# Reordering the beginning of the attention stage of a four-layer Metaformer kernel

## The chip, the cores and the metric

The kernel runs on one core of a Trainium2 chip, as one program. The metric is the device time of one execution in microseconds (us), from the median of three runs. The core has engines with instruction streams of their own, which wait for one another through semaphores: TensorE (PE; its weight loads are listed as PEld), VectorE (DVE), ScalarE (ACT), GpSimd (POOL) and SyncE (SP), which issues DMAs.

## The reference, cut to what matters

Four layers run on four images of 64 x 64 pixels with 64 channels (4096 tokens an image). Each layer normalises, mixes tokens in a way of its own, normalises again and runs a mixture of experts. Only the token mixer of the last layer is touched here: attention in which keys and values are the same projection and the query is the normalised input.

```python
x = x + attention(_ln_c(x), W_kv, b_kv)          # _ln_c: mean and variance over the 64 channels

def attention(x, W_kv, b_kv):                    # b, c, h, w = 4, 64, 64, 64
    v = einsum('bchw,oc->bohw', x, W_kv) + b_kv
    values = v.reshape(b, c, h*w).transpose(0, 2, 1)
    queries = x.reshape(b, c, h*w).transpose(0, 2, 1)
    attn = softmax(einsum('blc,btc->blt', queries, values) / sqrt(c), axis=-1)
    out = einsum('blt,btv->blv', attn, values)
    return out.transpose(0, 2, 1).reshape(b, c, h, w)
```

## The kernel before

The stages of the four layers follow one another, with a barrier of all engines between them. `attention` (L1889) has two blocks, each ending in a barrier.

**The first block** normalises X (`layer_norm`, L64) and turns it so that channels lie on partitions. DVE sums the channels in eight groups (L105); ACT makes means (L122); POOL subtracts them (L114); ACT squares (L126); DVE adds the squares (L150), inverts the deviation (L158) and scales (L178); PE transposes what is scaled (L354) and ACT copies it out of PSUM (L1973). On SP six small DMAs bring the weights (L1934 to L1939). DVE's program waits for all six (L1949), prepares the weights with twelve short instructions (L1951 to L1964) and only then calls `vector_normalise` (L1965).

**The second block** has a prologue and 512 steps. Numbers are kept in two parts for PE: a high part rounded to the matmul's format and a low part that holds the rest.

- *Key blocks.* An image has eight key blocks of 512 tokens. `keys_of` (PE, L2071) projects a block into one PSUM bank; `keys_high` (ACT, L2176 and L2178) writes the high parts, once as a whole into the buffer `key_high` and once into `key`; `keys_low` (DVE, L2235) subtracts `key_high` and writes the low parts. There is one `key_high` buffer, so ACT's next block waits for DVE's (L2175).
- *Query blocks.* The eight blocks of an image are copied (`queries_to`, ACT, L2189, two halves), rounded (`queries_high`, ACT, L2194) and split (`queries_low`, DVE, L2241). One buffer `query` serves all, so ACT's next copy waits for DVE's split of the last (L2188).
- *Maxima.* The softmax needs the largest score of each query ahead of its steps. A chunk of 512 queries (m = 0 to 31, eight an image) has 16 pairs: `pair` (PE, L2065) multiplies 128 queries with two key blocks, high parts alone, into two banks, and `largest_of` (DVE, L2246) reduces them to one column. After 16 pairs `largest_of_chunk` (L2250) takes the chunk's maxima, PE turns them (L2076) and `set_row` (L2257) writes them into a spare row of the queries. The pairs of a chunk are made in the steps of the chunk before, four of them two chunks ahead (`EARLY`).
- *Steps.* `two_steps` (L2109) makes two steps of a chunk: eight score matmuls (L2138, L2141), ACT's exponentials (L2214), the pairs of the coming chunk, and the products with the values (L2097). For m = 0 to 3 two key blocks of the next image are made at steps 8 and 12; from m = 1 one query block is made at steps 2 to 4.

What has no step ahead of it stands in the prologue, in this order on each engine: query block 0; the eight key blocks of image 0 one after another, in two of the score banks; query blocks 1 to 7; the 16 pairs of chunk 0 and the first four of chunk 1 (20 in all, L2155 to L2159) in the four score banks, with DVE's query splits between the reductions (L2289); then `turn_max(0)`, `set_row(0)` and the steps. `small` and `outs` are two further PSUM banks, unused until the end of the prologue.

Of the kernel before, what the change touches and what calls it, by code (L numbers as in the profile page):

```python
# [6 lines left out]
F32 = mybir.dt.float32  # L7
# [1881 lines left out]
def attention(nc, k, w_dram, same_dram, last_dram, bias_dram, kbias_dram, normed, next_var):  # L1889
# [14 lines left out]
    with ExitStack() as sems, ExitStack() as ctx:  # L1904
        def sb(name, shape, dt):
            return ctx.enter_context(nc.sbuf_tensor(name, shape, dt))
# [7 lines left out]
        key_bias, kept = sb("a_key_bias", [P, 2], F32), sb("a_kept", [P, 1], F32)  # L1914
        w_out, w_last, w_bias = sb("a_w_out", [P, C + 1], F32), sb("a_w_last", [P, C + 1], F32), sb("a_w_bias", [P, C + 1], F32)
        key = [sb(f"a_key{n}", [P, TOK], FR) for n in range(2)]
        key_high = sb("a_key_high", [P, BANK], FR)
        query_hh, query_ll = sb("a_query_hh", [P, TOK], FR), sb("a_query_ll", [P, TOK], FR)
        query = sb("a_query", [P, BANK], F32)
        value = sb("a_value", [P, TT, C], F32)  # L1920
# [7 lines left out]
        with ExitStack() as first:  # L1928
            turned = first.enter_context(nc.psum_tensor("a_turned", [P, 2, BANK], F32))
            block = first.enter_context(nc.Block())  # L1930

            @block.sync
            def _(sp):
                sp.dma_start(w_key[:], w_dram).then_inc(const_in, 16)  # L1934
                sp.dma_start(w_out[:], last_dram[0]).then_inc(const_in, 16)
                sp.dma_start(w_last[:], last_dram[1]).then_inc(const_in, 16)
                sp.dma_start(w_bias[:], bias_dram).then_inc(const_in, 16)
                sp.dma_start(key_bias[:, 0:1], kbias_dram).then_inc(const_in, 16)
                sp.dma_start(key_bias[:, 1:2], kbias_dram[0:1, :].to_broadcast([P, 1])).then_inc(const_in, 16)  # L1939

            @block.gpsimd
            def _(pool):
                ln.gpsimd_centre(pool)
                pool.memset(value[:, :, C - 1:C], 1.0).then_inc(fixed_set, 1)

            @block.vector
            def _(dve):

                dve.wait_ge(const_in, 96)  # L1949
                to_keys = w_key[:].rearrange("p i (h c) -> p (i h) c", c=C)  # L1950
                dve.tensor_tensor(to_keys[:, :, 1:C], to_keys[:, :, 1:C], to_keys[:, :, 0:1].to_broadcast([P, 4, C - 1]),  # L1951
                                  ALU.subtract).then_inc(weights_set, 1)
                dve.tensor_tensor(key_bias[:, 0:1], key_bias[:, 0:1], key_bias[:, 1:2], ALU.subtract).then_inc(weights_set, 1)
                dve.tensor_tensor(w_out[:], w_out[:], w_last[:], ALU.subtract).then_inc(weights_set, 1)
                dve.memset(kept[:], 1.0).then_inc(weights_set, 1)
                dve.wait_ge(weights_set, 4)
                dve.memset(to_keys[:, :, 0:1], 0.0).then_inc(weights_set, 1)
                dve.tensor_scalar(to_keys[:, :, 1:C], to_keys[:, :, 1:C], SCALE, None, ALU.mult).then_inc(weights_set, 1)
                dve.tensor_scalar(key_bias[:, 0:1], key_bias[:, 0:1], SCALE, None, ALU.mult).then_inc(weights_set, 1)
                dve.tensor_tensor(w_out[:], w_out[:], w_bias[:], ALU.add).then_inc(weights_set, 1)  # L1960
                dve.wait_ge(weights_set, 8)
                for row in (0, C):
                    dve.memset(key_bias[row:row + 1, 0:1], 1.0).then_inc(weights_set, 1)
                    dve.memset(kept[row:row + 1, :], 0.0).then_inc(weights_set, 1)  # L1964
                ln.vector_normalise(dve)  # L1965

            @block.scalar
            def _(act):
                def evacuate(h):
                    with act.Fori(h * UNITS // 4, (h + 1) * UNITS // 4) as uu:  # L1970
                        for r in range(2):
                            act.wait_ge(turned_ready, uu * 2 + (r + 1))
                            act.activation(norm_t[:, ds(uu * 2 * BAND + r * BAND, BAND)], turned[:, r, :], ACT.Copy)\  # L1973
                                .then_inc(norm_t_ready, 1)

                ln.scalar_squares(act, evacuate)

            @block.tensor
            def _(pe):
                turn_units(pe, k, ln, turned, turned_ready, norm_t_ready)  # L1980

        with ExitStack() as second:
# [22 lines left out]


            LATE = STEPS - EARLY
            FIRST_PAIRS = PAIRS_PER + EARLY
            ROW_AT = LATE + 1
            PROJECT_AT = 4  # L2010
            KEY_AT = (8, 12)
# [42 lines left out]
            def _(pe):  # L2054
                def pair(out, m, j):
                    a, h = j // PAIR_KEYS, j % PAIR_KEYS
                    if j == 0:
                        pe.wait_ge(query_split, m + 1)
                        if m % NCH == 0:
                            pe.wait_ge(key_high_ready, 2 * (m + KC))  # L2060
                            pe.wait_ge(key_low_ready, 2 * (m + KC))
                    for e in range(2):
                        keys = tiles_of(key[m // NCH % 2][own_half(e), 2 * h * BANK:(2 * h + 2) * BANK], e)
                        at = m % NCH * CH + a * P
                        mm = pe.matmul(out[:, e, :], query_hh[own_half(e), at:at + P], keys, start=True, stop=True)  # L2065
                    return mm
# [80 lines left out]
                            mix(m * STEPS + u - 2 + r)  # L2147
                    next_pair(m, u + 1)

                for h in range(KC):  # L2150
                    if h >= 2:
                        pe.wait_ge(key_high_ready, 2 * (h - 1))
                        pe.wait_ge(key_low_ready, 2 * (h - 1))
                    keys_of(h, scores[:, h % 2, 0, :])
                for j in range(FIRST_PAIRS):  # L2155

                    if j >= 2:
                        pe.wait_ge(first_read, j - 1)
                    pair(scores[:, j % 2], j // PAIRS_PER, j % PAIRS_PER).then_inc(first_ready, 1)  # L2159
                turn_max(0)  # L2160
                pe.wait_ge(first_read, FIRST_PAIRS)
                for m in range(ALL):
                    for u in range(0, STEPS, 2):
                        two_steps(m, u)
# [5 lines left out]
            def _(act):  # L2170
                def keys_high(block_at, bank):
                    to = key[block_at // KC % 2]
                    act.wait_ge(key_turned, block_at + 1)
                    if block_at:
                        act.wait_ge(key_low_ready, 2 * block_at)  # L2175
                    act.activation(key_high[:], bank, ACT.Identity, bias=key_bias[:, 0:1]).then_inc(key_high_ready, 1)  # L2176
                    for e in range(2):
                        mm = act.activation(tiles_of(to[own_half(e), columns(block_at)], e), tiles_of(bank[own_half(e), :], e),  # L2178
                                            ACT.Identity, bias=key_bias[own_half(e), 0:1])
                    mm.then_inc(key_high_ready, 1)  # L2180
# [19 lines left out]

                queries(0)
                for h in range(KC):
                    keys_high(h, scores[:, h % 2, 0, :])
                for h in range(1, KC):
                    queries(h)
                def take_sums(m):
                    act.wait_ge(outs_ready, m + 1)
# [2 lines left out]
                for m in range(ALL):  # L2210
                    blocks, q = key_blocks(m), query_block(m)
                    for u in range(STEPS):
# [3 lines left out]
                            take_sums(m - 1)  # L2216
                        if u in blocks:
                            keys_high(blocks[u], small[:])
                        if q is not None and u in (QUERY_AT, QUERY_AT + 1):
                            queries_to(q, u - QUERY_AT)  # L2220
                        if q is not None and u == QUERY_AT + 2:
# [4 lines left out]
            def _(dve):  # L2226
# [3 lines left out]
                def keys_low(block_at, bank):  # L2230
                    to = key[block_at // KC % 2]
                    dve.wait_ge(key_high_ready, 2 * block_at + 2)
                    for e in range(2):
                        low = own_half(1 - e)
                        dve.scalar_tensor_tensor(out=tiles_of(to[low, columns(block_at)], e), in0=tiles_of(bank[low, :], e),  # L2235
                                                 scalar=key_bias[low, 0:1], in1=tiles_of(key_high[low, :], e).bitcast(F32),
                                                 op0=ALU.add, op1=ALU.subtract).then_inc(key_low_ready, 1)

                def queries_low(block_at):
# [37 lines left out]
                                      own(next_var, 1, m).rearrange("p t c -> p (t c)"))  # L2277

                queries_low(0)
                for h in range(KC):  # L2280
                    keys_low(h, scores[:, h % 2, 0, :])
                queries_low(1)
                for j in range(FIRST_PAIRS):
                    dve.wait_ge(first_ready, j + 1)
                    largest_of(scores[:, j % 2], j % PAIRS_PER, first_read)
                    if j == PAIRS_PER - 1:
                        dve.wait_ge(first_read, PAIRS_PER)
                        largest_of_chunk(0)
                    if j % 2 and 1 + (j + 1) // 2 < KC:  # L2289
                        queries_low(1 + (j + 1) // 2)  # L2290
                set_row(0)
                for m in range(ALL):
                    blocks, q = key_blocks(m), query_block(m)
                    for u in range(STEPS):
# [11 lines left out]
                            centre(m - 1, (6, 7, 9, 10, 11).index(u))  # L2306
                        if u in blocks:
                            keys_low(blocks[u], small[:])
                        if q is not None and u == QUERY_AT + 2:
                            queries_low(q)  # L2310
                finish(ALL - 1)
# [132 lines left out]
```

## Time and profile before

| | us |
|---|---|
| median of three runs (lowest, highest) | 3547.93 (3532.89, 3548.12) |
| the profiled execution | 3528.54 |
| its span, first to last instruction | 3526.7 |
| attention's first block | 2166.0 to 2208.4 |
| prologue of its second block | 2208.4 to 2261.5 |
| the 512 steps | 2261.5 to about 3445 |

| engine | busy us (share of the span) |
|---|---|
| PE | 2960.4 (84%) |
| DVE | 2258.3 (64%) |
| ACT | 1209.1 (34%) |
| POOL | 1369.5 (39%) |

Times in rows count from the first instruction of the span. "Idle before" is the time an engine sat still ahead of an instruction, with what ended it. PEclk is the share of TensorE's full clock of 2.4 GHz that was granted in a stretch; 0.50 is 1.2 GHz throughout.

### The profile page before, as it was taken

The page shows a single profiled execution, that of the slowest core. Times are in us where ns is not written, and L with a number is a line of the kernel's source. Part 1 is how long each engine was busy: PE and PEld are TensorE (multiplying, and loading weights), DVE is VectorE, ACT ScalarE, POOL GpSimd, SP SyncE. Part 2 cuts the span into 40 slices and gives each one's busy share as a digit, 9 for nine tenths or more (in the row PEclk, how much of TensorE's full clock was granted, in tenths as well). Part 3 has the DMA queues.
Part 4 walks back from the last instruction along what each step waited for, and adds up shares of the span by engine and source line. Part 5 has one row for each costly group of instructions (what it writes and reads, how often), then busy time and mean ns, then how long its engine had stood idle before and what let it go on. Part 6 is the DMA issues. An engine that isn't in the chain of part 4 may idle for free. (4 is left out here: it accounts for less than half of the span.)

```text
span 3526.7 us, 43940 instructions
## 1 busy us (share of the span) xinstructions
PE 2960.4 (84%) x16555; PEld 1929.7 (55%) x16555; DVE 2258.3 (64%) x3442; ACT 1209.1 (34%) x1770; POOL 1369.5 (39%) x1306
## 2 busy tenths in 40 slices
PE   6688888888888888886985585799999999999997
PEld 3377777777677777673654363244444444444445
DVE  4656666666666666666957776566666666666654
ACT  4011111111111111115534353555455455554445
POOL 1477777777777777765962201000000000000000
PEclk8888888888888878887997797699999999999999
DMA  4753333333333333320002011000000000000004
GB/s 125 162 136 105 105 104 105 105 104 105 104 104 105 105 104 104 105 87 10 0 1 63 0 36 25 1 1 1 1 1 1 1 1 1 1 1 1 1 1 105
DMA packets 147448, 196.07 MB, mean 56 GB/s; under 512 B 93540, under 2 KB 106822, under 8 KB 146823
## 3 DMA queue, kind: packets, MB, share of 16 engines
q0 software_dynamic: 55296, 151.07, 14.7%
q1 hardware_dynamic: 92039, 43.43, 5.2%
q8 instruction: 79, 1.29, 0.1%
q14 instruction: 34, 0.28, 0.0%
HBM read 172.90 MB, written 21.50 MB: 55 GB/s over the span
## 5 line engine op out<-in xcount | busy, mean ns | idle before, releaser
L668 POOL DMA_INDIRECT g_corners<-corner_table,g_index x1152 | 1094.5, 950 | 436.2 <-issue 350.6
L834 PE MATMUL g_turned<-ident,g_weighted 128*128 128x128 f32 (+1 forms) x5120 | 806.3, 330 | 153.1 <-DVE g_weighted L685 153.1
L834 PEld LDWEIGHTS g_turned<-ident,g_weighted 128*128 128x128 f32 (+1 forms) x5120 | 774.2, 233 | 220.6 <-DVE g_weighted L685 175.3
L2246 DVE TENSOR_REDUCE a_piece_max<-a_pieces 128x1 f32<-128x1024 f32 x492 | 602.1, 1224 | 359.1 <-PE a_pieces L2065 356.6
L2214 ACT ACTIVATE a_probs<-a_scores 128x1024 f32<-128x1024 f32 x512 | 503.3, 1020 | 581.0 <-PE a_scores L2141 580.4
L2097 PE MATMUL a_outs<-a_probs,a_value 128*64 128x512 f32 x2048 | 495.7, 605 | 0.0
L685 DVE TENSOR_TENSOR g_weighted<-g_corners,g_weight_now 128x2304 f32<-128x2304 f32 x128 | 327.0, 2554 | 259.0 <-DMA g_corners<-corner_table,g_index 249.6
L885 ACT ACTIVATE g_sample_t<-g_turned 128x512 f32<-128x512 f32 x128 | 76.4, 597 | 945.1 <-PE g_turned L834 945.1
L2051 POOL COPY a_value<-layer_normed 128x1008 f32<-128x1008 f32 x8 | 8.2, 1028 | 973.7 <-PE a_outs L2097 954.4
L2138 PE MATMUL a_scores<-a_query_hh,a_key 128*128 128x512 f32 x1024 | 318.0, 431 | 3.7 <-DVE a_query_hh L2257 1.9
L842 PE MATMUL g_product<-g_w_conv,g_sample_t 128*128 128x64 f32 (+1 forms) x1280 | 187.8, 284 | 107.7 <-ACT g_sample_t L887 107.7
L2097 PEld LDWEIGHTS a_outs<-a_probs,a_value 128*64 128x64 f32 x2048 | 124.3, 136 | 235.6 <-issue 228.8
L842 PEld LDWEIGHTS g_product<-g_w_conv,g_sample_t 128*128 128x128 f32 (+1 forms) x1280 | 161.6, 190 | 147.1 <-ACT g_sample_t L887 138.6
L2138 PEld LDWEIGHTS a_scores<-a_query_hh,a_key 128*128 128x128 f32 x1024 | 174.7, 190 | 89.1 <-issue 48.1
L2065 PE MATMUL a_pieces<-a_key,a_query_hh 64*128 64x512 f32 x984 | 222.3, 448 | 1.3 <-DVE a_piece_max L2246 1.3
L2065 PEld LDWEIGHTS a_pieces<-a_key,a_query_hh 64*128 64x128 f32 x984 | 92.4, 184 | 222.0 <-DVE a_piece_max L2246 212.5
L990 POOL TENSOR_TENSOR w_feats<-w_feats,w_scaled 128x1024 f32<-128x1024 f32 x80 | 188.8, 2361 | 26.7 <-ACT w_scaled L1022 21.0
L2141 PE MATMUL a_scores<-a_query_ll,a_key 64*128 64x512 f32 x1024 | 188.9, 447 | 0.0
L863 PE MATMUL m_expert_out<-m_experts,m_tok_t 65*128 65x512 f32 x256 | 153.1, 728 | 1.7 <-DVE m_scaled L756 1.7
L1283 POOL MEMSET e_inv_own<- 128x2 f32 x3 | 0.3, 99 | 358.8 <-POOLq L57 358.8
L2141 PEld LDWEIGHTS a_scores<-a_query_ll,a_key 64*128 64x128 f32 x1024 | 76.6, 186 | 94.2 <-issue 94.2
L759 DVE TENSOR_REDUCE m_mixed<-m_scaled 128x128 f32<-128x1024 f32 x64 | 122.7, 1918 | 2.2
(362 smaller groups left out, 3312.6 us busy)
## 6 DMA issues: line engine op xcount, KB each, us to landing
g_corners<-corner_table,g_index POOLq DMA_INDIRECT x1152, 2.7
corner_table<-deform_normed SPq DMA_DIRECT2D x256, 64.0 KB, 1.8
e_w<-in_L_ffn_weight_dram SPq DMA_DIRECT2D x3, 2080.0 KB
load_x<-in_x_dram SPq DMA_DIRECT2D x4, 1024.0 KB, 7.0
out_dram<-layer_normed SPq DMA_DIRECT2D x16, 256.0 KB, 2.1
e_sel<-in_sel_dram SPq DMA_DIRECT2D x3, 512.0 KB
w_proj<-in_proj_dram SPq DMA_DIRECT2D x1, 768.0 KB, 4.5
c_blocks<-in_conv_w_dram SPq DMA_DIRECT2D x1, 576.0 KB
```

Source lines behind the costliest of these rows:

```text
L668: pool.indirect_dma_start(corners[r][:, t].rearrange("p k c -> p (k c)"), None, rows[s], bass.IndirectOffsetOnAxis(ap=index_now[r][:, t:t ...
L685: dve.tensor_tensor(weighted[s % 2][:].rearrange("p n (k c) -> p k n c", c=C), corners[s][:], wt, ALU.mult) .then_inc(weighted_ready, 1)
L834: mm = pe.matmul(turned[0:part, h * P:(h + 1) * P], weighted[s % 2][:, n, at], k.ident[:], start=(n == 0), stop=(n == 3))
L842: mm = pe.matmul(product[:, 0:C], sample_t[0:part, h, :], w_conv[0:part, h, :], start=(h == 0), stop=(h == 4))
L863: mm = pe.matmul(expert_out[:, t, :], tok_t[:, (2 * a + t) * P:(2 * a + t + 1) * P], experts[:], start=True, stop=True)
L990: pool.tensor_tensor(acc, acc, scaled[:, tap % 2, :], ALU.add).then_inc(pool_done, 1)
L2065: mm = pe.matmul(out[:, e, :], query_hh[own_half(e), at:at + P], keys, start=True, stop=True)
L2097: mm = pe.matmul(outs[e * C:(e + 1) * C, :], value[:, 2 * u + e, :], probs[:, g % 4, e, :], start=(u == 0), stop=(u == STEPS - 1), skip_gr ...
L2138: pe.matmul(scores[:, r, e, :], key[n % 2][:, tiles[r][e]], query_hh[:, at], start=True, stop=False)
L2141: mm = pe.matmul(scores[:, r, e, :], key[n % 2][own_half(e), tiles[r][e]], query_ll[own_half(e), at], start=False, stop=True)
L2214: act.activation(probs[:, u % 4], scores[:, u % 2], ACT.Exp).then_inc(probs_ready, 1)
L2246: dve.tensor_reduce(piece_max[:, a, h:h + 1], banks.rearrange("p e q -> p (e q)"), AX_X, ALU.max, negate=True).then_inc(done, 1)
```

## The change

DVE's first block begins with the norm; its wait for the six DMAs and the twelve weight instructions follow it. In the prologue of the second block, key blocks go through the banks `small` and `outs` instead of two score banks, and `key_high` has two buffers. Chunk 0's pairs are taken by key blocks (outer) and query tiles (inner), so that four pairs need only two key blocks; PE issues the key blocks 2 to 7 between the first twelve pairs, each behind an even pair, and waits ahead of each fourth pair for ACT's high parts alone. DVE does the low parts of those blocks between the reductions. Query blocks 1 to 3 are made in the prologue: split 1 behind the first 16 reductions, splits 2 and 3 behind the last. Query blocks 4 to 7 are made in steps 0 to 11 of chunk 0, one of their three ACT instructions a step.

```diff
-        key_high = sb("a_key_high", [P, BANK], FR)
+        key_high = [sb(f"a_key_high{n}", [P, BANK], FR) for n in range(2)]
...
             def _(dve):
+                ln.vector_normalise(dve)
                 dve.wait_ge(const_in, 96)
...
-                ln.vector_normalise(dve)
...
-            FIRST_PAIRS = PAIRS_PER + EARLY
+            FIRST = [a * PAIR_KEYS + h for h in range(PAIR_KEYS) for a in range(LT)] + [PAIRS_PER + j for j in range(EARLY)]
+            AT_FIRST = 4
...
-                        if m % NCH == 0:
+                        if m and m % NCH == 0:
...
-                for h in range(KC):
-                    if h >= 2:
-                        pe.wait_ge(key_high_ready, 2 * (h - 1))
-                        pe.wait_ge(key_low_ready, 2 * (h - 1))
-                    keys_of(h, scores[:, h % 2, 0, :])
-                for j in range(FIRST_PAIRS):
-                    if j >= 2:
-                        pe.wait_ge(first_read, j - 1)
-                    pair(scores[:, j % 2], j // PAIRS_PER, j % PAIRS_PER).then_inc(first_ready, 1)
+                def first_keys(h):
+                    if h < KC:
+                        if h >= 2:
+                            pe.wait_ge(key_high_ready, 2 * (h - 1))
+                            pe.wait_ge(key_low_ready, 2 * (h - 1))
+                        keys_of(h, (small, outs)[h % 2][:])
+                first_keys(0)
+                first_keys(1)
+                for n, j in enumerate(FIRST):
+                    if n < PAIRS_PER and n % LT == 0:
+                        pe.wait_ge(key_high_ready, 4 * (n // LT + 1))
+                    if n >= 2:
+                        pe.wait_ge(first_read, n - 1)
+                    pair(scores[:, n % 2], j // PAIRS_PER, j % PAIRS_PER).then_inc(first_ready, 1)
+                    if n < PAIRS_PER and n % 2 == 0:
+                        first_keys(n // 2 + 2)
+                pe.wait_ge(key_low_ready, 2 * KC)
                 turn_max(0)
-                pe.wait_ge(first_read, FIRST_PAIRS)
+                pe.wait_ge(first_read, len(FIRST))
...
-                    if block_at:
-                        act.wait_ge(key_low_ready, 2 * block_at)
+                    if block_at >= 2:
+                        act.wait_ge(key_low_ready, 2 * (block_at - 1))
...
-                for h in range(1, KC):
+                for h in range(1, AT_FIRST):
                     queries(h)
...
+                        if m == 0 and u < 3 * (KC - AT_FIRST):          # ACT, behind the exponential of step u
+                            if u % 3 < 2:
+                                queries_to(AT_FIRST + u // 3, u % 3)
+                            else:
+                                queries_high(AT_FIRST + u // 3)
...
-                for h in range(KC):
-                    keys_low(h, scores[:, h % 2, 0, :])
-                queries_low(1)
-                for j in range(FIRST_PAIRS):
-                    dve.wait_ge(first_ready, j + 1)
-                    largest_of(scores[:, j % 2], j % PAIRS_PER, first_read)
-                    if j == PAIRS_PER - 1:
+                for h in range(2):
+                    keys_low(h, (small, outs)[h][:])
+                for n, j in enumerate(FIRST):
+                    if n == PAIRS_PER:
                         dve.wait_ge(first_read, PAIRS_PER)
                         largest_of_chunk(0)
-                    if j % 2 and 1 + (j + 1) // 2 < KC:
-                        queries_low(1 + (j + 1) // 2)
+                        queries_low(1)
+                    dve.wait_ge(first_ready, n + 1)
+                    largest_of(scores[:, n % 2], j % PAIRS_PER, first_read)
+                    if n < PAIRS_PER and n % 2 == 0 and n // 2 + 2 < KC:
+                        keys_low(n // 2 + 2, (small, outs)[n // 2 % 2][:])
+                for h in range(2, AT_FIRST):
+                    queries_low(h)
                 set_row(0)
...
+                        if m == 0 and u < 3 * (KC - AT_FIRST) and u % 3 == 2:   # DVE
+                            queries_low(AT_FIRST + u // 3)
```

## Rows read from the trace of the kernel before

**Rows 1.** Windows: length, busy time (instructions) by engine, PEclk, DMA share, GB/s.

```profile
2208.40:2231.60 23.20, 13.28 (x16) 3.45 (x16) 8.48 (x18) 15.10 (x29) 1.97 (x2) 0.65 0.00 0
2231.60:2261.50 29.90, 16.48 (x45) 6.10 (x45) 28.59 (x30) 14.69 (x21) 0.00 (x0) 0.50 0.00 1
...
2261.50:2302.20 40.70, 38.24 (x161) 16.87 (x161) 21.56 (x22) 18.63 (x22) 0.00 (x0) 0.90 0.00 0
```

**Rows 2.** Timeline (start, us, engine, line, operation) where attention and the last stage begin.

```profile
2166.03 0.35 SPq L1934 DMA_DIRECT2D a_w_key<-in_w_key_dram  x1
...
2171.05 0.42 DVE L1951 TENSOR_TENSOR a_w_key<-a_w_key 128x252 f32<-128x252 f32 x1 [5.93 <-DMA a_key_bias<-in_key_bias_dram]
...
2172.53 9.10 DVE L105 TENSOR_REDUCE a_total<-X 128x16 f32<-128x1024 f32 x8
...
3453.94 0.33 SPq L1263 DMA_DIRECT2D e_gate_w<-in_gate_dram  x1
...
3453.99 0.23 DVE L262 TENSOR_SCALAR e_vare<-layer_next_var 128x128 f32<-128x128 f32 x1 [1.21 <-PEq L57]
```

**Rows 3.** Timeline: the last copy of the first block, and DVE's next instruction.

```profile
2207.00 1.08 ACT L1973 ACTIVATE a_centred<-a_turned 128x512 f32 x2 [0.41 <-PE a_turned L354]
...
2208.43 0.06 DVE L211 MEMSET a_next_share<- 128x4 f32 x1 [4.21 <-PEq L1928]
```

**Rows 4.** Timeline: key blocks of the prologue on ACT, PE and DVE.

```profile
2208.39 1.95 PE L2071 MATMUL a_scores<-a_centred,a_w_key 128*128 128x512 f32 x4 [1.03 <-PEq L1928]
...
2210.41 0.67 ACT L2176 ACTIVATE a_key_high<-a_scores,a_key_bias 128x512 fp32r<-128x512 f32 x1
...
2210.98 0.94 ACT L2178 ACTIVATE a_key<-a_scores,a_key_bias 64x256 fp32r<-64x256 f32 x2
...
2215.75 2.05 PE L2071 MATMUL a_scores<-a_centred,a_w_key 128*128 128x512 f32 x2 [1.56 <-DVE a_key L2235]
...
2217.26 1.00 DVE L2235 SCALAR_TENSOR_TENSOR a_key<-a_scores,a_key_bias,a_key_high 64x256 fp32r<-64x256 f32 x2 [1.65 <-ACT a_key L2178]
```

**Rows 5.** Timeline: maxima and query blocks in the prologue, and its end.

```profile
2232.65 0.69 DVE L2241 TENSOR_TENSOR a_query_ll<-a_query,a_query_hh 128x512 fp32r<-128x512 f32 x1 [1.16 <-ACT a_query_hh L2194]
...
2233.37 1.47 ACT L2189 ACTIVATE a_query<-a_centred,a_kept 64x512 f32<-64x512 f32 x2 [0.76 <-DVE a_query_ll L2241]
...
2235.53 0.69 DVE L2241 TENSOR_TENSOR a_query_ll<-a_query,a_query_hh 128x512 fp32r<-128x512 f32 x1
...
2247.20 0.80 PE L2065 MATMUL a_scores<-a_key,a_query_hh 64*128 64x512 f32 x2 [0.34 <-DVE a_piece_max L2246]
...
2250.57 4.61 DVE L2246 TENSOR_REDUCE a_piece_max<-a_scores 128x1 f32<-128x1024 f32 x4
...
2259.96 1.38 DVE L2257 CAST a_query_hh<-a_small 1x512 fp32r<-1x512 f32 x2
```

**Rows 6.** Windows of TensorE's clock (columns as in rows 1).

```profile
2204.00:2206.00 2.00, 1.82 (x10) 1.14 (x8) 0.22 (x1) 1.30 (x4) 0.00 (x0) 0.70 0.00 0
...
2218.00:2223.00 5.00, 4.00 (x4) 1.00 (x4) 1.67 (x4) 3.02 (x6) 0.00 (x0) 0.50 0.00 0
...
2270.00:2272.00 2.00, 2.00 (x12) 0.57 (x10) 1.23 (x1) 1.94 (x2) 0.00 (x0) 0.99 0.00 0
```

**Rows 7.** Timeline: steps of chunk 0, at the low clock and then at the full one.

```profile
2267.16 2.07 PE L2138 MATMUL a_scores<-a_query_hh,a_key 128*128 128x512 f32 x4
...
2272.74 1.20 PE L2138 MATMUL a_scores<-a_query_hh,a_key 128*128 128x512 f32 x4
...
2274.41 1.94 ACT L2214 ACTIVATE a_probs<-a_scores 128x1024 f32<-128x1024 f32 x2 [2.47 <-PE a_scores L2141]
...
2276.64 0.50 PE L2065 MATMUL a_pieces<-a_key,a_query_hh 64*128 64x512 f32 x2
...
2277.07 1.20 PE L2138 MATMUL a_scores<-a_query_hh,a_key 128*128 128x512 f32 x4
...
2287.44 0.30 PEld L2138 LDWEIGHTS a_scores<-a_query_hh,a_key 128*128 128x128 f32 x2 [0.58 <-ACT a_probs L2214]
```

More of the change, by code:

```diff
@@ L2173, in keys_high @@
                     act.wait_ge(key_turned, block_at + 1)
-                    if block_at:
-                        act.wait_ge(key_low_ready, 2 * block_at)
-                    act.activation(key_high[:], bank, ACT.Identity, bias=key_bias[:, 0:1]).then_inc(key_high_ready, 1)
+                    if block_at >= 2:
+                        act.wait_ge(key_low_ready, 2 * (block_at - 1))
+                    act.activation(key_high[block_at % 2][:], bank, ACT.Identity, bias=key_bias[:, 0:1]).then_inc(key_high_ready, 1)
                     for e in range(2):
@@ L2202, in _ @@
                 for h in range(KC):
-                    keys_high(h, scores[:, h % 2, 0, :])
-                for h in range(1, KC):
+                    keys_high(h, (small, outs)[h % 2][:])
+                for h in range(1, AT_FIRST):
                     queries(h)
@@ L2235, in keys_low @@
                         dve.scalar_tensor_tensor(out=tiles_of(to[low, columns(block_at)], e), in0=tiles_of(bank[low, :], e),
-                                                 scalar=key_bias[low, 0:1], in1=tiles_of(key_high[low, :], e).bitcast(F32),
+                                                 scalar=key_bias[low, 0:1], in1=tiles_of(key_high[block_at % 2][low, :], e).bitcast(F32),
                                                  op0=ALU.add, op1=ALU.subtract).then_inc(key_low_ready, 1)
```

## Prediction, made before the change was run

> **What bounds the kernel now.** I read the table of engines first: PE is busy for 84% of the span, and no other engine for more than 64%. That is an average over stages, so the stage that the change touches was read by itself, in windows. In the prologue of attention's second block (2208.4 to 2261.5, 53.1 us) no engine is the bound throughout [rows 1]: while the key blocks are made PE is busy 13.3 of 23.2 us, ACT 15.1 and DVE 8.5, so they take turns; while the maxima are made DVE is busy 28.6 of 29.9 us. PE's clock is at its lower level for most of both. The steps behind it are PE's own: in chunk 0 PE is busy 38.2 of 40.7 us, a part of them at the low clock. Then I went through the timeline from the last instruction of the stage before to the first steps, engine by engine. Whatever comes out of this stretch moves everything behind it, since each stage ends in a barrier.
>
> **Part 1, the norm ahead of the weights.** DVE sits still for 5.93 us, from the end of its last stage at 2165.12, for the six DMAs, does twelve short instructions and begins the sums at 2172.53 [rows 2]. Without the wait it can begin when the stage does. SP's first instruction of the stage starts at 2166.03; where the last stage begins, DVE starts 0.05 us behind SP [rows 2]. So the sums begin at about 2166.08: 6.45 us earlier. The chain behind them (means, centring, squares, variances, scaling, transposes, copies) starts from the sums alone, so it moves as a whole. The six DMA issues stay where they are on SP and land beside the sums. The weight instructions, 1.48 us from 2171.05 to 2172.53, now stand behind DVE's last scaling. DVE is idle for 4.21 us there, as ACT's last copies run until 2208.08 [rows 3]; 1.48 us goes into that. Were the cover gone, it would cost up to 1.5 us. Term: -6.45 us (bounds -5 and -6.5).
>
> **Part 2, the prologue.** Let t = 0 be 2208.4. Query block 0, and key blocks 0 and 1 on PE and ACT, come as before, but ACT need not wait for DVE between the two: its block 0 runs from 2210.41 to 2211.92 [rows 4], 1.51 us, so block 1 ends at t = 5.0. DVE's low parts (1.00 us a block [rows 4]) end at t = 6.1, and pair 0 is there by then. Now rounds follow, six of them: one key block and two reductions each.
> What a round takes hangs on PE's clock. A pair takes 0.80 us [rows 5] at 1.2 GHz and 0.50 us [rows 7] at 2.4; a key block takes 2.05 us, or 1.95/2 = 0.98 us [rows 4]. A reduction repeats at 4.61/4, less the last one's tail: 1.13 us [rows 5].
> At the low clock PE is the bound: 2.05 + 2 x 0.80 = 3.65 us, and in every second round the next pair waits for ACT's high parts of the block just projected (1.5 us, less the pair that stands between): about 0.8 more, 4.05 us a round. The first twelve reductions end at t = 6.1 + 6 x 4.05 + 1.1 = 31.5.
> At the full clock DVE is the bound: 1.00 + 2 x 1.13 = 3.26 us. With about 0.95 us of idle in the first round they end at t = 6.1 + 12 x 1.13 + 6 x 1.00 + 0.95 = 26.6.
> Which level? PE's clock rose within 2204 to 2206, with PE busy 1.82 of 2.00 us, and by 2270 behind chunk 0's first steps [rows 6]. In the key blocks of before, with PE busy 4.00 of 5.00 us in short pieces, it stayed at 0.50 [rows 6]. In the new prologue PE waits about 3 us for ACT early (from t = 1.95), so I expect the clock to fall; then pair 0, block 2, pairs 1 and 2 and block 3 follow without a gap for 6.5 us at the low clock, more like the first two than the third. I take two rounds at the low clock and four at the full one: 26.6 + 2 x 0.8 = 28.2, and keep 26.6 and 31.5 as ends.
> The Trainium skill ("TensorE: Matmul & The Clock Gate", section "What's actually happening") says that the throttled clock is the default and that activity releases it. Taken by itself it gives 26.6 to 28.2; the third row above, at four fifths busy and still at half clock, is what speaks against leaning on it.
> Behind the twelve: four more reductions (4.6), the chunk's maximum and query split 1 (0.69; with the small reduction and two hops 0.95, my estimate), and four reductions (4.6) [rows 5].
> Then comes a wait that before did not have. DVE's split 2 stands behind the last reduction, ACT's copies for query block 3 wait for it, and split 3 waits for them. Rows of before show this loop: split at 2232.65, ACT's copies 1.47 from 2233.37, the next split at 2235.53, so 2.88 us; then split 3 (0.69), `set_row` (1.38) and 0.15 to the first score matmul [rows 5]: 5.1 us, of which 3.57 are new. Queued behind it on DVE is `set_row`, and PE stands still for it.
> First score matmul: t = 28.2 + 4.6 + 0.95 + 4.6 + 5.1 = 43.45, against 53.1 now. Term: -9.65 us (bounds 53.1 - 46.75 = -6.35 and 53.1 - 41.85 = -11.25).
>
> **Part 3, four query blocks in the steps.** Chunk 0 gets eight copies (about 0.73 each, half of 1.47) and four roundings (like the 0.67 of [rows 4]) on ACT, 8.6 us, and four splits on DVE, 2.8 us. Two steps repeat in 4.33 us at the full clock (2272.74 to 2277.07); ACT has two exponentials of together 1.94 in them and waits 2.47 us before [rows 7]. Two added instructions, 1.4 us, fit into that wait. DVE is busy 21.6 of 40.7 us in the chunk [rows 1] and has room for 0.69 each. The tight place is step 8: the exponential, a key block's high parts and now the rounding of query block 6 come together, and already before PE waited 0.58 us for ACT there [rows 7]. I charge one rounding: +0.65. Nothing exposed (0) and everything exposed (8.6 + 2.8 = +11.4) are the ends. At its beginning chunk 0 runs at the low clock: 5.58 us from 2267.16 to 2272.74 against 4.33 [rows 7]. The new prologue ends with PE idle for about 5 us, so this stays; its two slow pairs cost 2 x 1.25 = 2.5 us, and shifting where the clock rises is worth about 1 us either way.
> The second `key_high` buffer takes no time of its own. The waits `keys_high` has in later chunks look back one block further and are met long before.
>
> **Sum.** -6.45 - 9.65 + 0.65 = -15.45 us. Against the profiled execution, whose 3528.54 is its span of 3526.7 and 1.84 around it, that is 3513.1. That execution lies 19.4 below the median of the runs shown, 3547.93, and the lowest of these, 3532.89, is 15 below it. I apply the same difference to the median: 3532.5, called 3532.
>
> **The rivals.**
> *PE's clock stays at 1.2 GHz through the prologue.* For it: it did so from 2216 to 2270 [rows 1, 6]. Against: the gapless 6.5 us. Then -6.45 - 6.35 + 0.65 = -12.15: 3536.
> *It never falls, and chunk 0 starts at the full clock too.* Against: 3 us and 5 us of waiting PE. Then -6.45 - 11.25 + 0.65 - 2.5 = -19.55: 3528.
> *ACT's and DVE's added work in chunk 0 is exposed in full*, as the two wait for each other through the one `query` buffer and the exponentials queue behind. For it: the 0.58 us at step 8. Against: 2.47 us of waiting ACT in each other pair of steps [rows 7]. Then -16.1 + 11.4 = -4.7: 3543.
> *Slower than before:* the exposed work breaks PE's stream in chunk 0 so much that its clock stays at 1.2 GHz to the chunk's end. Place: steps 4 to 15, six pairs of steps at 1.25 more, 7.5 us; with the 11.4 this is 18.9 against 16.1 gained: 3550.7. It decides once the added work outgrows the 2.47 us of a pair of steps, which 1.4 us does not.
>
> **How the numbers follow.** Forecast 0.58 (its own range -12.5 to -18: 3530 to 3535), low clock 0.18, full clock 0.08, exposed work 0.12, slower 0.04. About 0.5%, 17.7 us, is what a measurement of this kernel can tell from no change; the limit lies at 3530.2, 2 us below the forecast. The runs shown spread over 15 us, so a median of the changed kernel may come out near the lower of them: 3532.89 - 15.45 = 3517, and 3513 by the profiled one. I give that a third. So: faster by over 0.5%, 0.08 from the full clock and about 0.34 from the forecast and the low clock with a low median: 0.42; within 0.5%: 0.54; slower by over 0.5%: 0.04. The range reaches from the lower median with 20 us gained (3513) to the exposed work (3543), widened by 1 or 2: 3512 to 3545.
>
> **What would show it.** Part 1: DVE's first instruction of attention is the sum over channels, within 0.1 us of SP's first DMA, the weight instructions follow the last scaling, and ACT's last copy still ends the block, 6.45 us earlier. Part 2: from the first key projection to the first score matmul 43.5 us (42 to 47); PEclk 0.50 for some 7 us from the first pairs and 1.00 behind that; reductions and low parts back to back on DVE; at the end a gap of about 2 us on DVE, ended by ACT's rounding. Part 3: chunk 0 is 0.65 us longer than 40.7, with PE's wait for the exponential at step 10 grown from 0.58 to about 1.2. The prediction is wrong if the prologue is not at least 6 us shorter, if ACT or DVE leads PE's waits in chunk 0, or if the stages behind it change by more than a few us.

## The result, and the profile after

The changed kernel takes 3521.68 us (median of 17 runs, 3514.68 to 3533.11); the kernel before, timed beside it, 3539.40 us (17 runs, 3529.00 to 3548.62). The ratio is 0.995, with a 95% interval of 0.9939 to 0.9962: 17.7 us faster, between 13.4 and 21.6. Forecast were 15.45 us. The time forecast, 3532 us, is 10 us above the measured one; 8.5 of these are the baseline, as the median of three runs that it started from (3547.93) lies that far above the median of 17 (3539.40). The profiled execution took 3519.83 us.

The stages of the profiled executions give less, 13.6 us. The table is read from timelines (e1 to e12 are the experiments below): "first block" runs from SP's first weight DMA to the first key projection, "twelve" is the time from there to the end of the twelfth reduction, "prologue" that to the first score matmul, "chunk 0" from there to chunk 1's first; "attention" runs from the first DMA to the last projection of an output. Columns without a number were not needed.

| kernel | first block | twelve | prologue | chunk 0 | attention | ratio to before (95%) |
|---|---|---|---|---|---|---|
| before | 42.36 | | 53.10 | 40.68 | 1282.0 | |
| changed | 35.75 | 29.2 | 45.19 | 41.58 | 1268.4 | 0.995 (0.9939, 0.9962) |
| e1, norm alone | 36.17 | | 53.12 | 40.84 | 1276.0 | 0.9977 (0.9963, 0.9992) |
| e2, prologue alone | 42.07 | 29.2 | 45.22 | 41.53 | 1274.6 | 0.997 (0.9958, 0.9982) |
| e3, all query blocks first | 35.70 | | 56.75 | 42.08 | 1280.4 | 0.9995 (0.9982, 1.0007) |
| e4, splits between | 37.29 | 30.4 | 42.96 | 41.63 | 1267.8 | 0.9959 (0.9942, 0.9976) |
| e5, one high-part buffer | 37.30 | 31.5 | 47.44 | 41.20 | 1271.8 | one run |
| e6, added TensorE work | 35.72 | 26.9 | 42.85 | 40.42 | 1264.9 | 0.9948 (0.9926, 0.9969) |
| e7, e4 and e6 | 36.17 | 28.2 | 40.71 | 42.02 | 1264.8 | 0.9921 (0.9903, 0.9939) |
| e8, changed again | 36.22 | 30.3 | 46.33 | 41.37 | 1269.9 | 0.9958 (0.9941, 0.9974) |
| e9, e7 again | 35.74 | 26.9 | 39.36 | 38.10 | 1259.2 | 0.9918 (0.9904, 0.9931) |
| e10, work in the steps too | 36.22 | 26.9 | 39.35 | 38.07 | 1259.5 | 0.9931 (0.9918, 0.9944) |
| e11, before again | 42.38 | | 53.09 | 40.68 | 1282.0 | 0.9995 (0.9982, 1.0007) |
| e12, before a third time | 42.55 | | 53.12 | 40.98 | 1282.6 | one run |

The spans of the two first profiles differ by 8.7 us only, since attention began at 2171.08 in the changed kernel and at 2166.03 before. That difference lies ahead of everything the change touches, and in other executions attention began anywhere from 2166 to 2181, so stages are compared by their own lengths. What is left of attention without first block, prologue and chunk 0 takes 1145.9 us in the kernel before and in the changed one, and 1145.8 to 1146.0 in every execution of the table: behind chunk 0 the change alters nothing.

The timeline of the changed kernel where the norm begins and ends (start, us, engine, line, operation; in brackets the idle time before it and what ended it):

```profile
2171.08 0.35 SPq L1934 DMA_DIRECT2D a_w_key<-in_w_key_dram  x1
2171.13 9.10 DVE L105 TENSOR_REDUCE a_total<-X 128x16 f32<-128x1024 f32 x8 [0.96 <-PEq L57]
...
2202.60 0.41 DVE L1952 TENSOR_TENSOR a_w_key<-a_w_key 128x252 f32<-128x252 f32 x1
...
2205.38 1.14 ACT L1973 ACTIVATE a_centred<-a_turned 128x512 f32 x2 [0.36 <-PE a_turned L354]
...
2206.86 0.06 DVE L211 MEMSET a_next_share<- 128x4 f32 x1 [2.83 <-PEq L1928]
```

They answer to [rows 2, 3]: DVE starts 0.05 us behind SP, where it waited 5.93 us and worked 1.48 before; the weight instructions stand behind the norm, and DVE is still idle for 2.83 us there, of 4.21 before.

The timeline of the prologue: ACT's second key block, then the two waits that end the maxima.

```profile
2210.38 0.69 ACT L2188 ACTIVATE a_key_high<-a_outs,a_key_bias 128x512 fp32r<-128x512 f32 x1
...
2240.80 0.69 DVE L2258 TENSOR_TENSOR a_query_ll<-a_query,a_query_hh 128x512 fp32r<-128x512 f32 x1
...
2241.64 1.22 PE L2068 MATMUL a_scores<-a_key,a_query_hh 64*128 64x512 f32 x4 [2.49 <-DVE a_query_ll L2258]
2242.47 4.62 DVE L2263 TENSOR_REDUCE a_piece_max<-a_scores 128x1 f32<-128x1024 f32 x4 [0.98 <-PE a_scores L2068]
...
2247.01 0.68 DVE L2258 TENSOR_TENSOR a_query_ll<-a_query,a_query_hh 128x512 fp32r<-128x512 f32 x1
2247.72 1.47 ACT L2201 ACTIVATE a_query<-a_centred,a_kept 64x512 f32<-64x512 f32 x2 [4.06 <-DVE a_query_ll L2258]
...
2249.88 0.69 DVE L2258 TENSOR_TENSOR a_query_ll<-a_query,a_query_hh 128x512 fp32r<-128x512 f32 x1 [2.19 <-ACT a_query_hh L2206]
...
2252.02 2.05 PE L2141 MATMUL a_scores<-a_query_hh,a_key 128*128 128x512 f32 x4 [5.40 <-DVE a_query_hh L2274]
```

ACT's block 1 follows block 0 without an idle gap. These lines show two waits of DVE. The later one, 2.19 us for ACT's rounding, was forecast. The one of 0.98 was not. Pairs and reductions are numbered from 0, so pair 16 is the first of chunk 1, and `pair` waits at j = 0 for the split of that chunk's queries. Split 1 stands on DVE behind reduction 15, so PE can't prepare pair 16 while DVE reduces; PE's line at 2241.64 shows it waiting for that split.

Windows of the changed kernel (length, busy time by engine, PEclk) through the rounds, and over chunk 0:

```profile
2212.00:2217.00 5.00, 4.82 (x10) 1.41 (x10) 3.89 (x6) 1.56 (x4) 0.00 (x0) 0.67 0.00 0
2217.00:2222.00 5.00, 4.27 (x10) 1.54 (x10) 4.59 (x6) 2.10 (x5) 0.00 (x0) 0.50 0.00 0
2222.00:2227.00 5.00, 3.54 (x11) 1.25 (x10) 3.98 (x6) 2.38 (x6) 0.00 (x0) 0.80 0.00 0
2227.00:2232.00 5.00, 4.53 (x8) 1.13 (x7) 4.58 (x7) 1.51 (x3) 0.00 (x0) 0.54 0.00 2
2232.00:2237.00 5.00, 2.63 (x7) 0.86 (x6) 4.17 (x5) 3.58 (x6) 0.00 (x0) 0.50 0.01 3
...
2252.00:2293.60 41.60, 38.60 (x161) 16.98 (x161) 24.05 (x26) 26.40 (x34) 0.00 (x0) 0.89 0.00 0
```

The clock fell as forecast. The 0.80 of 2222 to 2227 and the 0.54 behind it mean that it stood at 2.4 GHz only from about 2224 to a little past 2227, some 3 us, and was back at 1.2 GHz for the rest of the prologue. In chunk 0 [rows 1] ACT is busy 26.4 us instead of 18.6 and DVE 24.1 instead of 21.6, and PE hardly more (38.6 against 38.2). The tight place of [rows 7], where PE's weight loads waited 0.58 us for an exponential, is now in PE's own row of the timeline (0.81 us; the weight loads wait 1.2 us there):

```profile
2277.47 0.73 PE L2141 MATMUL a_scores<-a_query_hh,a_key 128*128 128x512 f32 x2
...
2279.01 0.73 PE L2141 MATMUL a_scores<-a_query_hh,a_key 128*128 128x512 f32 x2 [0.81 <-ACT a_probs L2226]
...
2283.43 1.49 PE L2141 MATMUL a_scores<-a_query_hh,a_key 128*128 128x512 f32 x4
```

This sixth pair of steps takes 5.96 us (2277.47 to 2283.43).

### The profile page after: what moved, and what is told of

Read it like the earlier page. It is cut to its first block and busy times, and to the rows that moved or that the text cites. A ratio compares the mean times of both kernels' runs of the same rounds, so it can differ in the third digit from the quotient of the medians.

```text
span 3518.0 us, 43943 instructions
## 1 busy us (share of the span) xinstructions
PE 2958.5 (84%) x16555; PEld 1930.1 (55%) x16555; DVE 2257.2 (64%) x3442; ACT 1208.3 (34%) x1770; POOL 1370.8 (39%) x1306
```

## The experiments

The theory after the result: norm and prologue add up, the prologue is DVE's own work plus two waits, plus what TensorE's low clock adds. Rivals: the parts share a gain; the second buffer carries the prologue; the clock is a bystander.

**e1 and e2: one part at a time.** e1 is the kernel before with

```diff
+                ln.vector_normalise(dve)
                 dve.wait_ge(const_in, 96)
...
-                ln.vector_normalise(dve)
```

> The kernel before with the norm alone moved ahead of the weights. If the parts add up, as the traces of before and after say: first block 35.7 us instead of 42.35, prologue 53.1 as before, so 6.6 us faster (ratio 0.998). If the norm were held by something else that the new prologue also freed, the first block would stay above 40 us and the gain under 3 us.

e2 is the changed kernel with these lines moved back.

> The changed kernel with the norm back behind the weights. If the parts add up: first block 42.35 us, prologue 45.2, chunk 0 41.6, so 7.0 us faster than before (ratio 0.998). If the two parts share a gain of some 4 us more, which would explain why the timed gain of the whole (17.7) is larger than the 13.6 of the traces, the two runs alone sum to 13 to 14 and not to 17.7; if the surplus lies in one part, that one shows 10 or 11.

In the traces e1's first block is 36.17 us with the prologue of before, and e2's prologue 45.22 with the first block of before (42.07). Attention is 6.0 and 7.4 us shorter, 13.4 together, against 13.6 in the changed kernel: the parts add up, and the traces show no gain that they share. The timed gains are 8.1 us (2.8 to 13.1) and 10.6 (6.4 to 14.9). The timed gain of the changed kernel is 4 us above that of its traces, and intervals this wide can't place those 4 us in one part.

**e3: all query blocks in the prologue.**

```diff
-            AT_FIRST = 4
+            AT_FIRST = 8
```

> The changed kernel with all eight query blocks in the prologue, splits 2 to 7 behind the last reduction. If the loop of split, copies, rounding, split behind the last reduction is what sets the prologue's end: four more loops of 2.88 us, first score matmul 11.5 us later (prologue 56.7), chunk 0 back to 40.7, in all 10.6 us slower than the changed kernel. If ACT runs ahead of DVE and the tail is only the splits (0.69 each), 2.8 us later and in all about 1.9 slower.

The prologue is 56.75 us (56.7 expected), longer than the 53.10 of before, and the timed gain is gone (0.9995). The timeline shows the loop, one round of five like it, with the period 2.88 us and DVE idle for 2.19 in each:

```profile
2246.38 0.69 DVE L2258 TENSOR_TENSOR a_query_ll<-a_query,a_query_hh 128x512 fp32r<-128x512 f32 x1 [2.19 <-ACT a_query_hh L2206]
2247.10 1.46 ACT L2201 ACTIVATE a_query<-a_centred,a_kept 64x512 f32<-64x512 f32 x2 [0.76 <-DVE a_query_ll L2258]
2248.60 0.63 ACT L2206 ACTIVATE a_query_hh<-a_query 128x512 fp32r<-128x512 f32 x1
2249.26 0.69 DVE L2258 TENSOR_TENSOR a_query_ll<-a_query,a_query_hh 128x512 fp32r<-128x512 f32 x1 [2.19 <-ACT a_query_hh L2206]
...
2260.06 2.04 PE L2141 MATMUL a_scores<-a_query_hh,a_key 128*128 128x512 f32 x4 [16.94 <-DVE a_query_hh L2274]
```

So moving query blocks into the steps pays with the splits behind the reductions; before, the same splits cost 0.69 each between them. Whether all eight would fit between the reductions of the new order, no run shows. Chunk 0 did not return to 40.7: its second pair of steps took 7.00 us (2265.73 to 2272.73, with matmuls at the low clock until their last) instead of the 5.58 of [rows 7], and the chunk 42.08. But its sixth pair, in which this run adds nothing, did return:

```profile
2286.54 1.61 PE L2141 MATMUL a_scores<-a_query_hh,a_key 128*128 128x512 f32 x4
...
2291.84 1.48 PE L2141 MATMUL a_scores<-a_query_hh,a_key 128*128 128x512 f32 x4
```

It takes 5.30 us, as in the kernel before (5.30) and not the 5.96 of the changed kernel, and the weight loads wait 0.58 us for the exponential again. In all runs with the added query work this pair takes 5.94 to 5.97 us, so that work costs 0.66 us there.

**e4: the splits between the reductions.**

```diff
+            SPLIT_AFTER = {12: 1, 15: 2, 18: 3}
...
                         largest_of_chunk(0)
-                        queries_low(1)
...
                         keys_low(n // 2 + 2, (small, outs)[n // 2 % 2][:])
+                    if n in SPLIT_AFTER:
+                        queries_low(SPLIT_AFTER[n])
-                for h in range(2, AT_FIRST):
-                    queries_low(h)
                 set_row(0)
```

> The changed kernel with split 1 behind reduction 12, split 2 behind 15 and split 3 behind 18, in place of behind 16 and behind the last. If the loop behind the last reduction (DVE idle 2.19) and PE's wait for split 1 ahead of pair 16 (DVE idle 0.98) are pure idle time of DVE: first score matmul 3.1 us earlier, prologue 42.1 us. If ACT's copies come too late for the new places, the waits move into the reductions and the prologue stays above 44 us.

From the twelfth reduction to the first score matmul it takes 12.5 us instead of 16.0: 3.5 us gone, a little more than the two waits (3.17). The timeline of DVE's last instructions has no idle time in front of any:

```profile
2253.91 0.68 DVE L2259 TENSOR_TENSOR a_query_ll<-a_query,a_query_hh 128x512 fp32r<-128x512 f32 x1
2254.51 1.22 DVE L2264 TENSOR_REDUCE a_piece_max<-a_scores 128x1 f32<-128x1024 f32 x1
2255.65 1.38 DVE L2275 CAST a_query_hh<-a_small 1x512 fp32r<-1x512 f32 x2
```

The prologue is shorter by 2.2 us only (42.96, not 42.1), as the twelve reductions ended at 30.4 instead of 29.2. Up to there the order is the same in both kernels; what differs is PEclk, 0.50 through the first two rounds here and 0.67 at their beginning there. The timed ratio can't tell 2 us.

**e5: one high-part buffer.**

```diff
-        key_high = [sb(f"a_key_high{n}", [P, BANK], FR) for n in range(2)]
+        key_high = [sb("a_key_high", [P, BANK], FR)] * 2
...
-                    if block_at >= 2:
-                        act.wait_ge(key_low_ready, 2 * (block_at - 1))
+                    if block_at:
+                        act.wait_ge(key_low_ready, 2 * block_at)
```

> The changed kernel with one key_high buffer again, so that ACT's block h waits for DVE's low parts of block h-1. If the buffer matters only where two key blocks follow each other with nothing between (blocks 0 and 1): block 1 on ACT starts about 1.1 us later, the rounds behind it are unchanged as DVE has done the last block's low parts long before, and the prologue is about 46.3 us (45.2 with two). If the second buffer is what lets the blocks go between the reductions, each round loses about 1 us and the prologue is 51 us or more.

DVE's low parts of block 1 start 6.21 us into the prologue (2219.00 - 2212.79), against 5.10 (2211.93 - 2206.83): 1.11 us later.

```profile
2219.00 1.00 DVE L2252 SCALAR_TENSOR_TENSOR a_key<-a_outs,a_key_bias,a_key_high 64x256 fp32r<-64x256 f32 x2 [1.65 <-ACT a_key L2190]
```

Where the clock is full the rounds are as long as with two buffers (DVE's low parts of blocks 2 and 3 start 3.29 us apart, as those of 4 and 5 do in the changed kernel). The prologue was 47.44 us, 1.1 above what I expected; the twelve reductions ended at 31.5, of which 1.1 is the buffer, and the remaining 30.4 is about what e8 took with two (30.3). By this one run the buffer is worth about 1.1 us, and the interleaving doesn't rest on it.

**e6: work for TensorE.** In the first block and the steps nothing is changed; the added results are read by nothing.

```diff
                 first_keys(1)
+                for _ in range(3):
+                    pe.matmul(pieces[:, 0, :], w_key[:, 0, :], norm_t[:, 0:BANK], start=True, stop=True)
...
                         first_keys(n // 2 + 2)
+                    if n % 2 or n >= 12:
+                        pair(pieces, 0, 0)
...
                 turn_max(0)
+                for _ in range(4):
+                    pe.matmul(pieces[:, 0, :], w_key[:, 0, :], norm_t[:, 0:BANK], start=True, stop=True)
```

> The changed kernel with TensorE work added that nothing reads, in the prologue's unused banks: three key projections behind block 1, one pair behind each odd pair and behind each of the last eight, four key projections behind turn_max. If TensorE's low clock is what makes the rounds longer than DVE's own work: granted clock 1.00 from the first pair on, the first twelve reductions end 26.6 us into the prologue instead of 29.2, the prologue is about 42.6 us, and chunk 0 starts at the full clock and is 2.5 us shorter (39.1). If the clock does not come back, the added work lies on TensorE's path at half speed: the first twelve reductions end later than 31 us and the prologue is 48 us or more.

PEclk is 1.00 in every window of 4 us until 24 us into the prologue; here are two of the six, the first rounds and the last:

```profile
2217.71:2221.71 4.00, 3.40 (x13) 1.26 (x12) 2.62 (x5) 2.33 (x6) 0.00 (x0) 1.00 0.00 0
...
2233.71:2237.71 4.00, 2.66 (x12) 1.08 (x12) 3.94 (x6) 2.31 (x5) 0.00 (x0) 1.00 0.01 2
```

The twelve reductions end at 26.9 (26.6 expected) and the prologue is 42.85 (42.6): the rounds are DVE's own 3.29 us once the clock is full. So the low clock is what made them longer. Chunk 0 missed: 40.42, not 39.1. It began at the full clock and lost it in its first steps. By the timed ratio e6 can't be told from the changed kernel (0.9948 and 0.995).

**e7 and e9: both.** The edits of e4 and e6, with `range(1)` behind `turn_max`.

> e4 and the added TensorE work of e6 together (one projection behind turn_max in place of four, as the wait there is shorter). If both are right and additive: first twelve reductions end 26.6 us into the prologue, 12.6 us from there to the first score matmul as in e4, prologue 39.2 us; chunk 0 about 39 us; in all 8.5 us faster than the changed kernel and 22 faster than before (ratio 0.994 or below). If DVE was not the bound behind the clock, the prologue stays at 42 us or more.

> The kernel of e7 once more, beside the changed kernel. By its trace (prologue 40.7 us against 45.2, chunk 0 42.0 against 41.6) it is 4 us faster than the changed kernel: ratio to before 0.001 below that of e8. If the 0.9921 of e7 was the gain and its trace an unlucky execution, 0.002 to 0.003 below.

e7's profiled execution had a prologue of 40.71 us: its clock was 0.50 for a while in the third round. At 3531.24 us it was the slowest of e7's seven, whose median is 3514.03. e9, the same program, had 39.36 (39.2 expected) and chunk 0 in 38.10. Windows of e9: the rounds, the rest of the prologue, chunk 0's beginning and its rest.

```profile
2205.60:2232.40 26.80, 18.82 (x62) 6.82 (x62) 22.01 (x31) 16.08 (x30) 1.93 (x2) 1.00 0.00 1
2232.40:2244.90 12.50, 9.94 (x34) 4.21 (x35) 12.31 (x15) 5.43 (x7) 0.00 (x0) 0.59 0.00 1
2244.90:2253.00 8.10, 6.76 (x32) 3.15 (x32) 4.27 (x4) 5.86 (x8) 0.00 (x0) 1.00 0.00 0
2253.00:2283.00 30.00, 28.35 (x130) 11.93 (x128) 19.77 (x22) 20.44 (x27) 0.00 (x0) 1.00 0.00 1
```

Behind the twelfth reduction DVE is busy 12.31 of 12.50 us, so the clock of 0.59 there costs next to nothing. Against e8, timed beside it, e9 is faster by 0.0040 of 3540, 14 us; the traces show 10.7 of it. It beats both kernels: 3511.11 us (3510.16 to 3515.99).

**e8: the changed kernel again.**

> The changed kernel once more, beside e9 and e10 on one chip. Its traces gave 13.6 us where the timed gain was 17.7 (13.4 to 21.5). If the surplus is spread of the executions: a ratio of 0.996 (14 us). If it is real and lies where the profiled executions did not show it: 0.995 or below again.

0.9958 (0.9941 to 0.9974): 14.9 us. Its interval and that of the first measurement overlap, and the 13.6 us of the traces lie in both, so the 17.7 may be spread. Its prologue is 46.33 us where the first had 45.19.

**e10: work in the steps too.**

```diff
                     next_pair(m, u)
+                    if m == 0 and u == 0:
+                        pe.matmul(small[:], w_key[:, 0, :], norm_t[:, 0:BANK], start=True, stop=True)
```

> The kernel of e7 with one more key projection that nothing reads, where TensorE waits 1.3 us for VectorE between steps 0 and 1 of chunk 0. In e6 and e7 chunk 0 began at the full clock and lost it again in its first four steps. If that wait is why: the clock stays at 1.00 through chunk 0, which takes 39.1 us instead of 40.4 and 42.0. If the clock falls for another reason, chunk 0 stays at 40.5 us or more.

Chunk 0 took 38.07 us at the full clock. But e9 without the edit took 38.10, so this doesn't show that the wait between steps 0 and 1 takes the clock away. What decides it stays open. Timed, e10 gains nothing on e9 either (3516.94 against 3511.11 us).

**e11 and e12: the kernel before against itself.**

> The kernel before against itself, for what a timed ratio of this kernel can show, and for a second profiled execution of it. The timed gains were 2 to 6 us above what the traces gave for the same kernels. If the timing leans to the kernel that is tried, the ratio here is 0.998 or 0.999 and not 1. If the first profiled execution of before had a short attention by chance, this one shows a first block above 42.4 us, a prologue above 53.1 or chunk 0 above 40.7, together by 2 us or more. If neither, the surplus is spread of the executions.

> The kernel before once more, for a third profiled execution. By the traces of before and of e1 the prologue takes 53.1 us whatever the clock does ahead of it, as ACT and DVE set it: 53.0 to 53.3, first block 42.0 to 43.9, chunk 0 40.0 to 41.5. If its prologue too moves with TensorE's clock as the changed one's does (45.2 to 46.3), it is 54 us or more.

The ratio is 0.9995 (0.9982 to 1.0007). The prologue of before takes 53.09 and 53.12 us, with a PEclk of 0.60 in its first 23.2 us in e12 against 0.65 in the first execution, here in windows of e12 that answer to [rows 1]:

```profile
2212.30:2235.50 23.20, 14.24 (x16) 3.67 (x16) 8.49 (x18) 15.10 (x29) 1.99 (x2) 0.60 0.00 0
2235.50:2265.40 29.90, 16.47 (x44) 6.05 (x44) 28.59 (x30) 14.74 (x21) 0.00 (x0) 0.50 0.00 1
```

There ACT and DVE in turn set the key blocks and DVE the maxima, with slack on PE. In the new prologue that slack is used up at the low clock, so its length moves with the clock. The profiled attention of before was thus no lucky one (1282.0, 1282.0 and 1282.6 us). Still no timed gain is below that of its trace; several are 2 to 6 us above (29.0 against 22.8 in e9), and in e7 10.8. The timing showed a lean of 0.0005 towards the kernel that is tried, but its interval allows 0.0018, 6.4 us, so a lean of that size is not excluded. The start of attention, too, moves by 15 us between executions. Which of the two, or which stretch of the unprofiled executions, holds the rest, no run here shows.

## Why the prediction was right or wrong

The direction and the size held: 15.45 us forecast, 13.6 in the traces, 17.7 and 14.9 timed. In the traces the sum missed by one term, the gain of the prologue, which was 1.7 too large; the other two were off by 0.25 or less. That the first timed gain lies above the forecast and not below it, the traces don't explain, so it does not speak for the terms.

*Part 1, the norm:* -6.45 forecast, 6.6 measured (6.1 to 6.7 where the first block took 35.7 to 36.2; 5.1 in e4 and e5, where it took 37.3 at a granted clock of 0.59 over the block, against 0.67 in the changed kernel). The 6.6 lie 0.1 beyond the bound of 6.5. The start 0.05 us behind SP, the shift of the whole chain and the cover for the weight instructions are all in the rows. e1 shows the term by itself.

*Part 2, the prologue:* -9.65 forecast, -7.91 measured (-6.8 in e8). The failed step is twofold. First, a wait overlooked: I cost split 1 at its own 0.69 us, the small reduction and two hops, 0.95 us, and did not ask who waits for it. PE does, ahead of pair 16, and DVE lost 0.98 us: 1.90 us lie between reductions 15 and 16. Second, the clock: I let it rise after two rounds and stay, 28.2 us for the twelve reductions; it rose for some 3 us and fell again, 29.2 and 30.3 us in the two profiled executions. e6 shows that this is the clock's price, since 26.9 us remain with the clock full, the end I had kept at 26.6. The other terms held: the start, the loop behind the last reduction (5.0 us from there to the score matmul, 5.1 forecast) and its 2.88 us, which e3 multiplied.

The Trainium skill's rule of that place ("TensorE: Matmul & The Clock Gate", section "What's actually happening"), that activity releases the throttled clock, agrees with the rounds of e6 and e9: added work that nothing reads brought PEclk there from 0.50 to 0.80 up to 1.00 and made the prologue shorter. Behind the rounds of e9 the clock fell to 0.59 in spite of the added pairs, so the rule alone would not have given this prologue's clock.

*Part 3, the steps:* +0.65 forecast for chunk 0, +0.90 measured, +0.7 to +0.9 in e2 and e8. The tight place was where it was forecast: the sixth pair of steps is 0.66 us longer (5.96 against 5.30), the weight loads' wait for the exponential grew from 0.58 to 1.2, and without the added work both are as before (e3). The seventh pair is 0.14 shorter, and the remaining 0.4 lie in the second pair, 5.98 us against 5.58, in which the clock rises; in the kernel before it took up to 5.89 (e12). The rival that the added work is exposed in full (+11.4) is excluded, and so is the slower one, as PEclk is 0.89 over the chunk. One sign was ill chosen: DVE does lead PE's waits in chunk 0, by 1.3 us between steps 0 and 1, but it did so by the same 1.3 us before.

*The rivals:* the clock that stays low throughout lay nearest to the traces, 12.15 us against 13.6 (12.1 in e8), though its 31.5 us for the twelve reductions are more than the 29.2 and 30.3 that came. The clock that is full throughout, with its 11.25 us and 2.5 us in chunk 0, is what e9 made happen with its added work: 26.9 us for the twelve reductions and 38.10 for chunk 0.

## What to carry to other kernels

When work is interleaved, list for every moved instruction who waits for it on each engine, not only what it costs; the wait of 0.98 us here stood in a helper's condition for the first item of a chunk. A small instruction that closes a loop between two engines belongs between the long ones of its engine, not behind the last: 0.69 us there, 2.88 us here. And where TensorE is nearly the bound at 1.2 GHz and far from it at 2.4, work that nothing reads, put into its waits, can shorten the stage, as in the prologue of e6 and e9.

## What the runs showed of the hardware

TensorE's clock rose and fell within one stretch of 25 us and differed between executions of one program: the twelve reductions took 29.2 and 30.3 us in the changed kernel's two, 28.2 and 26.9 in e7 and e9. The mean granted clock over the twelve was 0.68 in both executions of the changed kernel, so the mean doesn't tell the length; in which rounds it was low differed. The first block moved with the clock too, between 35.7 us (0.67) and 37.3 (0.59). Two executions of one program differed by 1.1 to 1.4 us in the prologue and by 3.9 in chunk 0 (42.02 and 38.10, e7 and e9), so a single profiled execution doesn't settle a smaller difference in such a stage.
